# Mamba layer: C queued behind one expert pair, convolution split evenly, reverse dt chain directly behind the forward one

**Trace summary.** The page is one execution under the profiler, slowest core; times in us unless marked ns, Lnnn a source line. Parts: engine busy times, 40 slices in busy tenths (PEclk is TensorE's granted clock), DMA queues, the critical chain, the costliest instruction groups (busy, mean ns, idle before and its releaser), DMA issues.

```text
span 121.4 us, 2324 instructions; the slowest of 8 cores (118.9 to 121.4 us)
## 1 busy us (share of the span) xinstructions
PE 101.0 (83%) x931; PEld 73.4 (60%) x931; DVE 60.7 (50%) x157; ACT 45.0 (37%) x116; POOL 25.4 (21%) x32
## 2 busy tenths in 40 slices
PE   6858996898999998790058999988898999999990
PEld 6844665637789994360057677965476643457770
DVE  0023383567162549979960496845383507444202
ACT  4000335209992635295200999100245013231100
POOL 2001010100010133400499469404010203000000
PEclk9999999999999999999657999999999999999999
DMA  4999999999999999925199970000000000000000
GB/s 97 260 280 321 319 312 334 309 345 322 335 331 331 319 330 343 334 83 160 22 165 245 279 258 0 0 5 0 0 0 5 0 0 0 3 5 0 0 0 16
DMA packets 4002, 19.64 MB, mean 162 GB/s; under 512 B 492, under 2 KB 1164, under 8 KB 2712
## 3 DMA queue, kind: packets, MB, share of 16 engines
q1 hardware_dynamic: 3992, 19.50, 51.9%
HBM read 19.44 MB, written 0.06 MB: 161 GB/s over the span
## 4 chain that ended last, share of the span: by engine, by line
PE 65%; DVE 17%; DMA 5%; ACT 4%; issue 3%; POOL 2%; SPq 0%; DVEq 0%
PE PS L1290 11%; PE PS L987 8%; PE PS L1401 7%; PE PS L1378 5%; DMA w_embed<-in_embed 5%; PE PS L1263 4%; PE PS L1037 3%; PE PS L1381 3%; PE PS L1391 3%; POOL w_a_wo L400 2%; DVE ssm_state L835 2%; PE PS L1042 2%; PE PS L1146 2%; PE PS L1179 1%; DVE w_embed L835 1%
## 5 line engine op out<-in xcount | busy, mean ns | idle before, releaser
L987 PE MATMUL PS<-w_embed 128*128 128x128 f32 x104 | 17.2, 296 | 1.6 <-DVE h L663 0.4
L987 PEld LDWEIGHTS PS<-w_embed 128*128 128x128 f32 x104 | 14.0, 190 | 4.6 <-issue 1.3
L1290 PE MATMUL PS<-w_a_wo,w_embed 128*128 128x128 f32 x32 | 5.5, 343 | 7.4 <-POOL w_a_wo L400 7.4
L364 POOL TENSOR_TENSOR rstd<-variance_eps,neg_half 64x1 f32<-64x1 f32 x6 | 3.5, 594 | 35.3 <-DVE variance_eps L627 35.3
L1290 PEld LDWEIGHTS PS<-w_a_wo,w_embed 128*128 128x128 f32 x32 | 5.2, 256 | 7.8 <-POOL w_a_wo L400 7.8
L1401 PE MATMUL PS<-w_m_down,w_m_up 128*64 128x192 f32 x96 | 8.5, 329 | 0.0
L1263 PE MATMUL PS<-w_a_qk,moe_hidden 64*128 64x512 f32 x24 | 6.8, 640 | 1.8 <-ACT moe_hidden L445 1.0
L1401 PEld LDWEIGHTS PS<-w_m_down,w_m_up 128*64 128x64 f32 x96 | 6.6, 137 | 1.3 <-issue 0.5
L440 ACT ACT_TABLE_LOAD x5 | 6.4, 1283 | 0.8 <-PEq L1522 0.7
L1378 PE MATMUL PS<-w_m_up,xT 128*64 128x384 f32 x32 | 6.0, 499 | 0.4 <-DVE xT L632 0.4
L601 ACT ACTIVATE w_a_qk<-PS 128x768 f32<-128x768 f32 x4 | 3.2, 808 | 8.4 <-PE PS L1381 8.4
(11 more groups left out here) (239 smaller groups left out, 206.3 us busy)
## 6 DMA issues: line engine op xcount, KB each, us to landing
w_m_down<-in_m_down SPq DMA_DIRECT2D x5, 1152.0 KB, 27.9
w_m_up<-in_m_up SPq DMA_DIRECT2D x4, 1152.0 KB, 26.8
w_m_up<-in_m_up SPq DMA_DIRECT2D x1, 1296.0 KB, 15.1
w_m_up<-ssm_c_scratch SPq DMA_DIRECT2D x2, 512.0 KB, 5.6
w_attn<-in_attn SPq DMA_DIRECT2D x1, 864.0 KB, 21.2
w_embed<-in_embed SPq DMA_DIRECT2D x1, 768.0 KB, 5.8
w_a_qk<-in_a_qk SPq DMA_DIRECT2D x1, 768.0 KB, 8.2
w_a_v<-in_a_v SPq DMA_DIRECT2D x1, 576.0 KB, 10.4
```

What stands on the lines that cost most here:

```text
L987: pe.matmul(PS[:, bank, 256:384], operand, operand, start=True, stop=True)
L1290: mm = pe.matmul(sum_at(c), ident[:], in_order(state[u % STATES_KEPT][:, n:n + 2], d), start=False, stop=(n == STATE - 2 and d == 1), skip ...
```

**Old kernel.**

| what | us |
| --- | --- |
| time, median of 3 (lowest to highest) | 124.77 (124.11 to 125.64) |
| profiled execution | 123.5 |
| its span, slowest core | 121.4 |
| cores of that execution | 118.9 to 121.4 |
| PE busy | 101.0 (83%) |
| DVE busy | 60.7 (50%) |
| ACT busy | 45.0 (37%) |
| POOL busy | 25.4 (21%) |
| L1290, sums of states: idle before, released by POOL L400 | 7.4 |
| L835, one scan of 128x1024 | 2.3 |
| GpSimd product L400 on ssm_state, 128x1024, each | 2.5 |
| C read back, issue to landing, 512 KB each | 5.6 |

**Computes.**

```python
def _one_direction(xz, conv_w, conv_b, x_proj_w, dt_w, dt_b, A_log, D):
    xin, z = (xz[:, :d_inner], xz[:, d_inner:])                 # d_inner = 384
    xc = silu(causal_depthwise_conv(xin, conv_w, conv_b))       # 4 taps
    x_dbl = einsum('bdl,cd->bcl', xc, x_proj_w)
    dt_r, Bm, Cm = x_dbl[:, :12], x_dbl[:, 12:28], x_dbl[:, 28:]
    dt = softplus(einsum('brl,dr->bdl', dt_r, dt_w) + dt_b)
    A = -exp(A_log)
    # h = h * exp(dt*A) + dt*B*u for each token, y = sum over 16 states of h*C, plus u*D
    y = _selective_scan(xc, dt, A, Bm, Cm, D)
    return y * silu(z)
out = one_direction(xz, ...) + one_direction(xz reversed, ..._b) reversed
out = einsum('bdl,od->blo', out, out_proj_w)
```

**Change tried.** Two C round trips now stand behind the first expert pair instead of the third. VectorE convolves two forward channel tiles and one reverse tile, TensorE one forward and two reverse ones; the gate's SiLU and the reverse SiLU are done by ScalarE before it changes its table. The reverse rank projection, dt and B columns directly follow the forward ones on TensorE, in banks of their own. The forward softplus takes minus the absolute value on VectorE. The upper half of unit 4 is multiplied by C on VectorE.

```diff
@@ sync
-            for p in range(EPAIRS - 1):
-                experts(p)
+            experts(0)
             for d in range(2):
                 sp.wait_ge(m_dtrc, d + 1)
                 sp.dma_start(c_scratch[d], dtr[RANK + STATE:XP, d]).then_inc(m_cout[d], 16)
...
-            experts(EPAIRS - 1)
+            for p in range(1, EPAIRS):
+                experts(p)
@@ gpsimd
             skips(0)
+            skips(1)
             b_diagonal(0)
             pool.wait_ge(m_exps, 2)
             exponents()
-            skips(1)
-            times_c(0)
-            pool.wait_ge(m_exps, 3)
             b_diagonal(1)
-            for u in range(1, 4):
+            for u in range(4):
                 times_c(u)
             times_c(4, 0)
-            times_c(4, 1)
             times_c(5, 0)
@@ scalar
+            act.wait_ge(m_z, Z_STEPS["copied"])
+            act.activation(zgate[:], zgate[:], ACT.Silu).then_inc(m_z, 1)
...
+            act.wait_ge(m_cv, 2)
+            act.activation(xc[:, 1, 1:CT], conv_back, ACT.Silu).then_inc(m_silu, 1)
+            act.wait_ge(m_taps, 3 * (TAPS - 1))
+            act.activation(xc[:, 1, 0], conv[:, 2], ACT.Silu).then_inc(m_silu, 1)
             act.preload_act_table_set("natural_log_exp_and_others")
...
-            softplus_abs(0)
             softplus_exp(0)
-            softplus_ln(0)
             act.wait_ge(loaded["m_a"], 16)
             act.activation(exp_a[:], W["m_a"][:], ACT.Exp).then_inc(m_ea, 1)
-            act.wait_ge(m_cv, 2)
-            act.wait_ge(m_round, 1)
-            act.activation(back_e, conv_back, ACT.Exp, scale=-1.0).then_inc(m_back, 1)
+            softplus_ln(0)
+            softplus_abs(1)
+            softplus_exp(1)
+            act.wait_ge(m_bc, 2)
+            copy(bt[:, 1], PS[:, B_BANKS[1], 0:HALF_STATES]).then_inc(m_btc, 1)
             dtu_copy(0)
             decays_from_exponents(0)
             dtu_copy(1)
...
+            softplus_ln(1)
             decays_from_exponents(1)
-            decays(2, 0, 4)
...
+            decays(2)
             decays_from_exponents(2)
@@ vector
+            def minus_abs():
+                dve.wait_ge(m_raw, 1)
+                dve.tensor_scalar(sp_c[:, 0], sp_raw[0], 0.0, None, ALU.max).then_inc(m_spos, 1)
+                dve.wait_ge(m_spos, 1)
+                dve.scalar_tensor_tensor(sp_a[:, 0], sp_c[:, 0], -2.0, sp_raw[0], ALU.mult, ALU.add).then_inc(m_sabs, 1)
...
             dt_rank_copy(0)
+            minus_abs()
             bt_copy(0)
+            dt_rank_copy(1)
             one_plus(0)
             rounding(0)
             positive_part(0)
             dt(0)
             dtu(0)
             exponents(0)
-            silu_back()
+            one_plus(1)
+            rounding(1)
             scan(0, 0)
...
             scan(0, 1)
-            scan(1)
-            one_plus(1)
             exponents(2)
-            rounding(1)
             positive_part(1)
             dt(1)
             dtu(1)
+            scan(1)
+            exponents(3)
             scan(2)
-            exponents(3)
             exponents(4)
             scan(3)
             exponents(5)
             scan(4, 0)
             scan(4, 1)
             scan(5, 0)
+            times_c(4)
             scan(5, 1)
-            times_c(5, slice(HALF_STATES, STATE))
+            times_c(5)
@@ tensor
             dt_rank(0)
-            convolve(1, 0)
-            convolve(1, 1)
+            pe.wait_ge(s_twice, 3)
+            channel_bias(sp_raw[1], W["m_dtb"][:, 1])
             dt_raw(0)
             b_columns(0)
...
+            dt_rank(1)
+            keep_warm(1, bank=0)
+            dt_raw(1)
+            b_columns(1)
...
             form_inputs(1)
-            dt_rank(1)
-            channel_bias(sp_raw[1], W["m_dtb"][:, 1])
-            dt_raw(1)
-            b_columns(1)
+            start_sums(0, CT - 1)
+            transpose_dtu(2)
             form_inputs(2)
-            pe.wait_ge(m_btc, 2)
-            start_sums(0, CT - 1)
             sum_states(0)
-            transpose_dtu(2)
             form_inputs(3)
```

More of the change, by code:

```diff
@@ L36 @@
 X_BANK, Z_BANK, CONV_BANKS = 0, 5, (2, 3)
-INPUT_BANKS, RAW_BANKS = (0, 2, 4), (1, 7)
+INPUT_BANKS, RAW_BANKS = (0, 2, 4), (1, 4)
 SUM_AT = ((6, 0), (6, 1), (7, 0))
-RANK_BANK, B_BANK = 6, 6
+RANK_BANKS = B_BANKS = (6, 7)
 DTU_PARTS = ((0, 0, 1), (0, 1, CT), (1, 0, CT))
@@ L65 @@
 EXPONENTS_BY_POOL = 1
-DIAG_EARLY, DIAGS = 3, (1 + CT) * TAPS
+DIAG_EARLY, DIAGS = 3, CT * TAPS
 IN_HALVES = (0, 4, 5)
 Z_STEPS = {"copied": 1, "silu": 2}
-BACK_STEPS = {"exp": 1, "one_plus": 2, "inverted": 3, "multiplied": 4}
+BY_VECTOR = ((0, 0), (0, 1), (1, 0))
 STATES_KEPT = 5
@@ L162, in build_tower @@
         zgate = sb("ssm_zgate", CT, TOK)
-        conv = sb("ssm_conv", CT - 1, TOK)
+        conv = sb("ssm_conv", len(BY_VECTOR), TOK)
         xc = sb("ssm_xc", 2, CT, TOK)
@@ L185, in build_tower @@
         twice = lambda v: v.unsqueeze(1).to_broadcast([128, 2, TOK])
-        in_pairs = lambda bank: PS[:, bank, 0:CT * 2 * TOK].rearrange("p (c a t) -> p c a t", a=2, t=TOK)
-        x_pairs, z_pairs, back_pairs = (in_pairs(k) for k in (X_BANK, Z_BANK, CONV_BANKS[1]))
+        in_pairs = lambda bank, n: PS[:, bank, 0:n * 2 * TOK].rearrange("p (c a t) -> p c a t", a=2, t=TOK)
+        x_pairs, z_pairs, back_pairs = in_pairs(X_BANK, CT), in_pairs(Z_BANK, CT), in_pairs(CONV_BANKS[1], CT - 1)
         last_pair = PS[:, CONV_BANKS[0], CT * TOK:(CT + 2) * TOK].rearrange("p (a t) -> p a t", t=TOK)
         conv_last, conv_back = last_pair[:, 0], back_pairs[:, :, 0]
-        back_e = by_token(PS[:, CONV_BANKS[0], (CT + 2) * TOK:(2 * CT + 2) * TOK])
         sp_e = [by_token(PS[:, CONV_BANKS[0], 0:CT * TOK]), by_token(PS[:, RAW_BANKS[1], CT * TOK:2 * CT * TOK])]
@@ L253, in build_tower @@
         m_tap3, m_taps = sem("ssm_conv_last_tap"), sem("ssm_conv_taps")
-        m_silu, m_z, m_back = sem("ssm_silu"), sem("ssm_z_silu_steps"), sem("ssm_silu_back_steps")
+        m_silu, m_z = sem("ssm_silu"), sem("ssm_z_silu_steps")
         m_bc, m_dtr = sem("ssm_bt_done"), sem("ssm_dt_rank_b_c_done")
@@ L259, in build_tower @@
         m_raw = sem("ssm_dt_raw")
-        m_sabs, m_sexp = sem("ssm_softplus_abs"), sem("ssm_softplus_exp")
+        m_spos, m_sabs, m_sexp = sem("ssm_softplus_positive"), sem("ssm_softplus_abs"), sem("ssm_softplus_exp")
         m_sw, m_ln, m_rest = sem("ssm_softplus_one_plus"), sem("ssm_softplus_ln"), sem("ssm_softplus_rest")
@@ L332, in scans_done @@
             return 1 + sum(2 if v in IN_HALVES[1:] else 1 for v in range(u)) + (part if u in IN_HALVES[1:] else 0)
-        def products_done(u, part=1):
-            return scans_done(u, part)
         def exponents_before(u):
@@ L342, in silu_done @@
         def silu_done(engine, d):
[L344 to L347, removed]
+            engine.wait_ge(m_silu, 2 * (d + 1))
         def along_rows(values, k, j0, j1):
@@ L409, in _ @@
             pool.wait_ge(loaded["eye_stack"], 16)
+            silu_done(pool, 1)
             skips(0)
+            skips(1)
             b_diagonal(0)
@@ L488, in diagonals @@
                 for i in range(first, last):
-                    d, c, k = (0, CT - 1, i) if i < TAPS else (1, i // TAPS - 1, i % TAPS)
+                    d, c, k = (0, CT - 1, i) if i < TAPS else (1, i // TAPS, i % TAPS)
                     act.activation(diag[i], ident[:], ACT.Identity, scale=W["m_conv"][:, d, c, k:k + 1]).then_inc(m_diag, 1)
@@ L501, in _ @@
             act.wait_ge(m_pad, 1)
-            for c in range(CT - 1):
-                act.activation(conv[:, c], xpad[:, c, 3:67], ACT.Identity, scale=W["m_conv"][:, 0, c, 3:4],
-                               bias=W["m_convb"][:, 0, c:c + 1]).then_inc(m_tap3, 1)
+            for j, (d, c) in enumerate(BY_VECTOR):
+                act.activation(conv[:, j], xpad[:, c, 3:67] if d == 0 else xpad[:, c, 66:2:-1], ACT.Identity,
+                               scale=W["m_conv"][:, d, c, 3:4], bias=W["m_convb"][:, d, c:c + 1]).then_inc(m_tap3, 1)
+            act.wait_ge(m_z, Z_STEPS["copied"])
+            act.activation(zgate[:], zgate[:], ACT.Silu).then_inc(m_z, 1)
             act.wait_ge(m_cv, 1)
             act.activation(xc[:, 0, CT - 1], conv_last, ACT.Silu, bias=W["m_convb"][:, 0, CT - 1:CT]).then_inc(m_silu, 1)
-            act.wait_ge(m_taps, (CT - 1) * (TAPS - 1))
-            act.activation(xc[:, 0, 0:CT - 1], conv[:], ACT.Silu).then_inc(m_silu, 1)
+            act.wait_ge(m_taps, 2 * (TAPS - 1))
+            act.activation(xc[:, 0, 0:CT - 1], conv[:, 0:2], ACT.Silu).then_inc(m_silu, 1)
+            act.wait_ge(m_cv, 2)
+            act.activation(xc[:, 1, 1:CT], conv_back, ACT.Silu).then_inc(m_silu, 1)
+            act.wait_ge(m_taps, 3 * (TAPS - 1))
+            act.activation(xc[:, 1, 0], conv[:, 2], ACT.Silu).then_inc(m_silu, 1)
             act.preload_act_table_set("natural_log_exp_and_others")
@@ L516, in softplus_exp @@
                 act.wait_ge(m_sabs, d + 1)
```

(82 more changed lines are left out.)

**Forecast.** Late C was taken to hold back the sums, with VectorE setting the pace next. The stage was to end some 9 us sooner: 124.77 less 9 is 115.8; predicted 115.7 us, range 113.4 to 119.0.

**Outcome.** The kernel now needs 4.7% less time.

The changed kernel takes 118.59 us (median of 4 runs, 117.98 to 120.42) against 124.44 us (123.75 to 125.64) beside it: 5.85 us less, a ratio of 0.953 with an interval of 0.945 to 0.961. The profiled execution took 117.98 us with a span of 116.2 us.

What follows compares the result with a forecast made beforehand.

Steps and rivals of the forecast that it cites:

- an empty queue when the store is issued: DMA queue ahead of C: two pairs moved behind, some 14 us of queue; C lands near 49 to 50 us.
- ended near 75 us: Later expert pairs, moved behind C: not needed until about 90 us and landing near 75.
- hardly moves: First scan: one more dt chain on VectorE costs about 1 us, removed reciprocal and neighbours give back 1.4 and more.
- TensorE first sums about 54.5, then 14.8 us: TensorE sums: 17.9 us less 1.8 for low clock and 1.3 for earlier work, from about 54.5 to 69.5.
- VectorE sets the pace next.: VectorE from 51.4 us: 2.4 for a scan and 0.6 for exponents per unit, last sums near 70 to 71.5.
- should get in first: Exponents directly follow each scan, so go ahead of GpSimd's product; one took 2.82 us beside it, others 0.66.
- The strongest way to no gain is the low clock.: TensorE idling between 50 and 54 us could lower its clock: six units at 3.55 not 1.86, 10 us, giving 125.5.
- TensorE's 69.5 us: End of TensorE's sums, 14.8 us from about 54.5; VectorE's path put the last sums near 70 to 71.5.
- the low clock in the first sums: First 16 sum matmuls took 3.55 us at the low clock; 1.8 us was taken off TensorE's time for it.
- The 9.33 us of idling: GpSimd before its first product with C at 59.30 us, idle because C is late; first forward unit scanned by 51.74.

**Why the prediction was right in kind, and 3 us too hopeful.**

The kernel became faster by 5.85 us where 9 were forecast: 118.6 us against 115.7, inside the range. Below, "the stage" is the part that the change touches, from the writing of the padded convolution input to the last fold of the state sums; what follows it took 41.3 to 41.4 us on every core before and after. "The padded input" means the start of the instruction that writes it.

**The main cause: C behind one expert pair.** With C behind three expert pairs the transfer that spreads it was issued 12.1 us after the store, and the whole sum phase waited. Moving the C transfers alone in the kernel before brought 119.35 us against 126.22 on one chip, where the whole change brought 118.31; by the ratios that is 0.049 of 0.054. Moving them back alone in the changed kernel gave 123.56 against 124.68, a ratio of 0.989 where the whole change has 0.953: 0.011 of gain left of 0.047. So between three quarters and nine tenths of the gain is C's place. The forecast had this mechanism, and its early part in detail: an empty queue when the store is issued, the spreading transfer 1.4 us behind it, GpSimd's first product directly behind the first unit's scan. The expert pairs that moved behind C ended near 75 us, as forecast, and delayed nothing that follows.

**The first scan "hardly moves".** Right at the high clock: it starts 10.68 us after the padded input where the clock stays high until then, 10.90 before. On the slowest core it starts 13.09 us after it, because the clock had fallen.

**"TensorE first sums about 54.5, then 14.8 us".** The length was right (14.9 us). The start was the mis-sized term: 54.5 is 16.1 us after the padded input of the trace before (38.39); measured are 20.95 us on the slowest core and 18.10 on the best. With the C transfers moved alone, and the old order on TensorE, the first sums did start 16.2 us after it, on every core. So the rest of the change moved them back, and the timeline points to its new order of the reverse chain. The miss has two parts.

The first, 2.0 us, is on the best cores too. In the new order the transposes of the reverse product, their copy and the inputs of the first reverse unit stand ahead of the first sums; by its own times the forecast left 1.3 us between the reverse product dt times x (about 53.2) and the sums. On a core whose clock was back at the high level by then they take 2.4, as its timeline in the changed kernel shows (VectorE's last operation, then TensorE and ScalarE):

```profile
54.83 0.36 DVE L806 TENSOR_TENSOR moe_hiddenT<-PS,ssm_xc 128x192 f32<-128x192 f32 x1
...
55.24 0.88 PE L1230 MATMUL PS<-w_embed,moe_hiddenT 128*64 128x128 f32 x12 [0.95 <-DVE moe_hiddenT L806]
...
55.55 0.61 ACT L544 ACTIVATE w_a_v<-w_a_v 128x504 f32<-128x504 f32 x1
...
56.07 0.31 ACT L436 ACTIVATE moe_hiddenT<-PS 128x192 f32<-128x192 f32 x1
...
56.52 1.13 PE L1251 MATMUL PS<-w_a_qk,moe_hidden 64*128 64x512 f32 x4 [0.40 <-ACT moe_hiddenT L436]
...
57.58 2.05 PE L1278 MATMUL PS<-w_a_wo,w_embed 128*128 128x128 f32 x16
```

The copy (56.07) is ScalarE's and follows both the transposes and a decay that ScalarE had been busy with, so no run tells which of the two held it. The other 0.9 us lies ahead of this: the reverse product ended 15.7 us after the padded input on that core, against 14.8 in the forecast. GpSimd's product for these sums had long been ready there (started at 53.69, 2.65 us long).

The second is TensorE's clock, 2.85 us between the slowest core and the best (20.95 less 18.10), and the same 2.8 at the end of the stage (35.95 less 33.11). The slowest core ran at 1.2 GHz, a granted clock of 0.5, from 46 to 59.5 us. With eleven idle products added on TensorE the stage took 33.10 us on the four cores whose clock stayed at the high level, and 37.14 on the four where it fell. In a second profiled execution of the changed kernel the slowest stage was 34.40 us, so how much the clock takes varies from one execution to the next.

**"VectorE sets the pace next."** Wrong for the whole change: from the first sums to the end of the stage the chain is TensorE without a break. VectorE waited for TensorE's inputs before later scans. With the C transfers moved alone it is VectorE and then GpSimd that the chain runs over, until the last 16 products of the sums.

**Exponents "should get in first".** Right, at 0.66 us each; and this is the one gain of the rest of the change that the traces show, though no run tests it alone. With only the C transfers moved, two exponent groups stood behind one scan, and beside GpSimd's product they took 3.41 us; that kernel's stage is 35.53 us, against 33.11 at best and 34.10 on average with the whole change. On the slowest core the whole change took 35.95, no less: the falls of the clock, which the kernel with only C moved does not have in the stage, took the gain back there. The Trainium skill, "SBUF — State Buffer", section "Who interferes with whom", says that a VectorE instruction with two SBUF inputs and a GpSimd instruction that reads SBUF exclude each other, and that the one issued first goes first; the rows agree (0.66 when first, 3.41 for a pair whose second met a running product).

**"The strongest way to no gain is the low clock."** The right danger at the wrong time and price. The forecast looked for it in TensorE's idling between 50 and 54 us and priced it over six units of sums, 10 us. On the slowest core it came at 46 us, in a stretch that the profile shows as busy, and was over before the sums, so it cost about 3. (In the second profiled execution it reached into the first sums on one core, where 16 products took 3.15 us.)

**The sum of the shortfall.** The forecast stage on the traced core was 32.7 us (41.71 less 9). The best core needed 33.1 (0.4: the 2.0 us above, less the 1.6 that the forecast had left for VectorE behind TensorE's 69.5 us), the slowest 35.95 (2.85: the clock). 0.4 and 2.85 make 3.25, against 3.15 missing from the time. That the two agree so well is in part luck: the stage of the slowest core is 5.76 us shorter and the medians are 5.85 apart, but the spans of the two profiled executions differ by only 5.2, because the slowest core of the kernel before began its stage at 38.39 us and that of the changed kernel at 38.89. How early a core begins matters as much as the stage: in the second profiled execution of the changed kernel the slowest core was one that began at 40.70 us, after a fall of the clock near 10 us of the span.

Two terms of the forecast do not follow from their rows, without weight for the result: the low clock in the first sums is 1.7 us there (3.55 less 1.86), not 1.8, and 10 us on top of 115.8 is 125.8, not 125.5. The 9.33 us of idling began before the first unit was scanned; from the end of that scan to the product are 7.6 us.

What makes the clock fall stays partly open. A net 15 idle products of 128 columns added among the narrow ones took the falls from eight cores of eight to two of eight, so what TensorE is given in that stretch matters; but eleven of them left four falls, longer than some before, and no run tells narrow products from short gaps.

**What to carry to other kernels.**

A small transfer that a whole phase waits for should be placed in its queue by the time it is issued: compute from the bytes ahead of it when the queue runs dry, and move bulk weights behind it when they are needed late; here one reordered loop was worth most of a change that touched every engine. After taking a wait away, forecast the next bound with each engine's instruction order, not with its busy time alone, and read the granted clock and the start of the stage on all cores, since the slowest core makes the time. Idle products pay only where they delay nothing: a net 15 of them kept the clock high in the stage on six of eight cores, and yet these took 33.9 us for it, against 33.06 to 34.40 beside them without the added products. The times, 119.44 us against 118.31, say less: the slowest core of both profiled executions had lost its time near 10 us of the span, far ahead of the stage.

**What the runs showed of the hardware that was not expected.**

The clock fell in a busy stretch. Windows of the changed kernel's slowest core, then of the slowest core of the kernel in which the C transfers alone were moved; the columns are the stretch, its length, busy us of TensorE, of its weight loads, VectorE, ScalarE and GpSimd with counts, then granted clock, DMA share and GB/s:

```profile
42.00:46.00 4.00, 4.00 (x43) 3.30 (x42) 1.99 (x8) 2.56 (x6) 1.93 (x3) 0.99 0.14 52
46.00:50.00 4.00, 3.62 (x26) 2.86 (x27) 2.92 (x8) 1.41 (x6) 1.61 (x3) 0.50 0.43 151
```

```profile
46.00:50.00 4.00, 3.60 (x30) 2.21 (x28) 3.86 (x8) 2.02 (x6) 1.96 (x3) 1.00 0.37 131
...
58.00:62.00 4.00, 2.59 (x21) 1.62 (x22) 3.99 (x4) 3.56 (x13) 3.64 (x3) 1.00 1.05 172
```

The first kernel's TensorE is busy all through 42 to 46 us, mostly with rank, dt and B products of 8 to 64 columns, and drops to the low level; the second's is busy for 2.59 of 4 us from 58 to 62, with wide products before and after, and keeps the high one, as all cores of two profiled executions did in the stage. (The profile models the ends of products, so 4.00 of 4 us busy does not say that every part of the engine was in use.)

The Trainium skill, "TensorE: Matmul & The Clock Gate", section "What's actually happening", says that the clock follows how busy TensorE has been. The share of busy time in the profile did not show it here: 4.00 of 4 us busy stood right ahead of a fall, and 2.59 of 4 brought none.

The same program fell at different times on different cores: in two profiled executions of the changed kernel between 7 and 17 us after the padded input, for 3.4 to 13.7 us. The eight stages of one execution spread from 33.11 to 35.95 us, the longest on the core with the longest fall; with the C transfers moved alone, and no fall in the stage, they are 35.53 to 35.55.
